# Written orders for the first and the last round of a two-layer-pair graph kernel

## The chip, the cores and the metric

The kernel runs on one core of one Trainium2 chip. The metric is the time of one launch in device microseconds. Its median over the runs before the change is 2038.09 us (2038.08 to 2040.69, three runs).

## What is computed

x is 32 sequences of 256 rows and 384 features, adj holds zeros and ones. Two graph blocks of two layers each follow one another, each with an outer residual and layer norm:

```python
for l in range(2):      # first block: layers 0 and 1 of the kernel
    u = (h W_left h^T / sqrt(D)) on and above the diagonal, (h W_right h^T / sqrt(D)) below
    e = exp(u * adj-sided mask) * adj
    h = relu(norm((e / sum(e)) @ (h @ W_lin.T + b)))
x = layernorm(x + h)
for l in range(2):      # second block: layers 2 and 3
    a = softmax(h h^T / sqrt(D)) * adj, each row divided by its sum
    ctx = upper(a) @ (h Wl.T + bl) + diag(a) * (h Ws.T + bs) + lower(a) @ (h Wr.T + br)
    h = relu(norm(ctx))
x = layernorm(x + h)
```

All in float32 accuracy: each operand of a product is split into a high and a low part, and the product is the sum of three matmul passes.

## The kernel before, in words

The 32 sequences are taken in 16 pairs of two streams (s = 0, 1). One round works on one pair through four layers, with every step a *stage*, written as stage/layer/stream/part: `project` (three tiles a layer in layers 0 and 1, two sides each, 18 matmuls of 256 columns), `value` and `value_left`, `value_self`, `value_right` (9 matmuls of 384 columns), `score`, `attend`, `shift` (subtracts the row maximum in layers 2 and 3), `mask`, `probs`, `context`, `merge`, `norm`, `resid`, `stats`, `finish`, `turn` (transposes h into hT for the next layer; `turn/in` splits the loaded x^T).

Every engine runs its queue in the order of a written list. `PROGRAMS` (L38) holds one round's order for PE, ACT, DVE and POOL; a word ending in "-" belongs to the pair of the round before, so that one pair's layers 2 and 3 overlap with the next pair's layers 0 and 1. `written_out` (L115) unrolls it for all 16 pairs: items of a pair that does not exist fall out, so the first round is the steady order without the words with "-", and at the very end only the words with "-" of pair 15 remain. Products of PE go into four banks in turn (`GEMM_AT`, k modulo 4): a product waits until the one four before it is freed, by DVE's `split_lo` (L738) or ACT's copy. `seed_` words are ACT copies (L605) that put the bias into a bank ahead of a value product.

The first round has to bring in the weights too: 12 matrices of three chunks each (192 KB a chunk). SP issues the loads, ACT casts each chunk to its high part (`chunk_hi`, L590), DVE subtracts for the low part (`chunk_lo`, L729) and raises `w_ready`. Chunks 0 to 11 have slots of their own, in `arena` and `x_mid`; chunks 12 to 35 reuse four slots of `x_mid` as a ring, so SP waits for the split of chunk n - 4 ahead of the load of chunk n. ACT and DVE split six chunks (`AHEAD`) before their program; the others are put in by `written_out` behind turns, projections and values, and ahead of the first stage that needs them (`WEIGHTS_BY`). PE waits for all chunks of the matrices that a stage reads: for the first projection six. SP's order is xT of stream 0, chunks 0 to 7, the first bias row, xT of stream 1, adj (three forms) of stream 0, `ln_cols`, chunks 8 to 11, adj of stream 1, the other bias rows (1344 KB), `ln_rows` (768 KB), chunks 12 to 35, x. `const_loaded` counts `ln_cols` and `ln_rows` together.

Lines to follow the rows by: L438 and L443 are `project`'s matmuls (with hT's high part, then its remainder), L391 those of values and scores, L525 of contexts, L494 of `shift`, L507 of `turn`; L624 is ACT's cast of xT, L747 DVE's remainder of it, L610 ACT's high part of a product, L668 and L662 the exp of layers 0 and 1 and of 2 and 3, L679 the cast of `probs`.

Of the kernel before, what the change touches and what calls it, by code (L numbers as in the profile page):

```python
# [91 lines left out]


def stage_of(word):

    stage, layer, stream, part = (word.rstrip("+-").split("/") + ["0"])[:4]
# [7 lines left out]
TAKES = {engine: [(ahead(word), stage_of(word)) for word in text.split()] for engine, text in PROGRAMS.items()}  # L104

NW = 12
CHUNKS = NW * KC
AHEAD = 2 * KC

# [5 lines left out]
def written_out(engine):  # L115

    chunks = list(range(AHEAD, CHUNKS)) if engine in ("act", "dve") else []
    out = []  # L120

    def split(n):
        out.extend((0, (WEIGHT, c, 0, 0)) for c in chunks[:n])
        del chunks[:n]
    for turn in range(-1, PAIRS + 1):
        for later, item in TAKES[engine]:
            i = turn + later
            if not 0 <= i < PAIRS:
                continue
            if i == 0:  # L130
                split(max(0, KC * WEIGHTS_BY.get(item[:2], 0) - (CHUNKS - len(chunks))))
            out.append((i, item))
            if i == 0 and item[0] in (TURN, PROJECT, VALUE):
                split(1 if item[0] != TURN and item[3] else 2)
    return out

# [28 lines left out]
def build(nc, x_d, xT_d, adj_d, adjT_d, side_d, w_d, bias_d, lncol_d, lnrow_d, out_d):  # L165
    ctx = ExitStack()
    with ctx:
# [82 lines left out]
        w_ready = sem("w_ready")  # L250
        const_loaded = sem("const_loaded")
        pool_const = sem("pool_const")
# [3 lines left out]
        seeded = sem("seeded")  # L256
        bias_loaded = sem("bias_loaded")
        gemm_filled = sem("gemm_filled")
# [54 lines left out]
        def _(sp):  # L313
# [21 lines left out]
            def load_chunk(n):  # L335
                at, use = slot(n)
                if use:
                    sp.wait_ge(w_ready, n - ring + 1)
                sp.dma_start(slots[at], w_d[n // KC, (n % KC) * P:(n % KC + 1) * P, :]).then_inc(w_loaded[at], 16)  # L339

            load_xT(0, 0)
            for n in range(8):
                load_chunk(n)
            sp.dma_start(bias_rows[:, 0:1, :], bias_d[0:1, :].partition_broadcast(P)).then_inc(bias_loaded, 16)
            load_xT(1, 0)
            load_adj(0, 0)
            sp.dma_start(ln_cols[:, :, :, :], lncol_d).then_inc(const_loaded, 16)
            for n in range(8, 12):
                load_chunk(n)
            load_adj(1, 0)  # L350
            sp.dma_start(bias_rows[:, 1:NBIAS, :], bias_d[1:NBIAS, :].partition_broadcast(P)).then_inc(bias_loaded, 16)
            sp.dma_start(ln_rows[:, :, :, :], lnrow_d.partition_broadcast(P)).then_inc(const_loaded, 16)
            for n in range(12, CHUNKS):
                load_chunk(n)
            for s in per:
                load_x(s, 0)
            for i in range(1, PAIRS):
# [15 lines left out]
        def _(pe):  # L373
# [55 lines left out]
            def project(i, item):  # L429
# [4 lines left out]
                for k in range(KC):  # L434
                    featured_hi(i, item, k)
                    for half, (to, w) in enumerate(sides):
                        for part, st in enumerate(weight(w, k, tile(g))):
                            nc.tensor.matmul(to, st, hT[s][:, 0, k, :], start=(k + half + part == 0), stop=False,  # L438
                                             skip_group_check=True)
# [123 lines left out]
            for i, item in PROGRAM["pe"]:  # L563
                stage, l, s, g = item
                if WEIGHTS_BY.get((stage, l), 0) > weights_here:
                    weights_here = WEIGHTS_BY[(stage, l)]
                    pe.wait_ge(w_ready, KC * weights_here)
                if stage == PROJECT:
# [17 lines left out]
        def _(act):  # L586
            def chunk_hi(n):
                at, use = slot(n)
                act.wait_ge(w_loaded[at], 16 * (use + 1))
                nc.scalar.copy(w_hi[:, n // KC, n % KC, :], slots[at]).then_inc(w_hi_done, 1)  # L590

# [6 lines left out]
            def seed(i, item):  # L598

                k = GEMM_AT[i, item]  # L600
                if i == 0:
                    act.wait_ge(bias_loaded, 16 if item[1] == 0 else 32)
                if k >= GEMM_BANKS:
# [13 lines left out]
            def turn(i, item):  # L617
# [11 lines left out]
                else:  # L629
                    act.wait_ge(const_loaded, 32)  # L630

# [10 lines left out]

            for n in range(AHEAD):
                chunk_hi(n)
            act.wait_ge(bits_set, 2)
# [58 lines left out]
        def _(dve):  # L704
# [22 lines left out]
            def chunk_lo(n):  # L727
                dve.wait_ge(w_hi_done, n + 1)
                vec.tensor_tensor(w_lo[:, n // KC, n % KC, :], slots[slot(n)[0]], w_hi[:, n // KC, n % KC, :],  # L729
                                  ALU.subtract).then_inc(w_ready, 1)  # L730

            for n in range(AHEAD):
                chunk_lo(n)

# [355 lines left out]
```

## Time and profile before

| | before |
|---|---|
| median of 3 runs | 2038.09 us |
| the profiled execution's own time | 2037.62 us |
| its span, first to last instruction | 2035.9 us |
| busy PE / DVE / ACT / POOL | 1997.6 / 1528.4 / 1082.4 / 204.7 us |
| DMA moved | 74.7 MB, mean 37 GB/s |
| chain that ended last | PE 94%, DVE 3%, ACT 1%, DMA 1% |

The profile is one execution, in us from its first instruction. A busy time is the sum of an engine's instructions; idle time stands with what ended it. The chain that ended last is followed back from the last instruction, each piece from what released it. "PEclk" is the clock granted to PE, as a share; where no event was recorded yet, as at the start, it reads 1.00, and the matmuls' own spacing shows the level.

### The profile page before, as it was taken

To read this page: it belongs to the slowest core of one execution; us is meant where nothing else is said; L and a number is where in the kernel's file an instruction comes from. 1 tells how busy PE (TensorE), PEld (TensorE's weight loads), DVE (VectorE), ACT (ScalarE), POOL (GpSimd) and SP (SyncE) were. 2 spreads that over 40 slices of the span, in tenths; PEclk is the share of its full clock that TensorE was granted. 3 is DMA by queue.
4 is the path that set the end of the run, shared out by engine and by line. 5 is a ranking of instruction groups with operands and counts; after the bars stand their busy time and mean duration, and the time that the engine had idled before them with its cause. 6 is when DMAs were issued, how large, how long until landed. Compare 5 with 4: busy or idle time off the path is not lost.

```text
span 2035.9 us, 36195 instructions
## 1 busy us (share of the span) xinstructions
PE 1997.6 (98%) x12996; PEld 1974.5 (97%) x12996; DVE 1528.4 (75%) x4398; ACT 1082.4 (53%) x2373; POOL 204.7 (10%) x425
## 2 busy tenths in 40 slices
PE   7999999999999999999999999999999999999996
PEld 6999999999999999999999999999999999999996
DVE  5867778687777777777677786777867777777776
ACT  4564654646455465555645556455464645546454
POOL 1001010010100101011010100101001010010100
PEclk9999999999999999999999999999999999999999
DMA  5210010101101011010010101001010110101100
GB/s 198 67 44 21 18 60 18 48 24 32 40 17 55 17 32 40 17 55 18 31 40 17 55 24 40 24 17 56 24 47 24 32 40 17 55 17 32 40 1 16
DMA packets 62255, 74.68 MB, mean 37 GB/s; under 512 B 3840, under 2 KB 61824, under 8 KB 61952
## 3 DMA queue, kind: packets, MB, share of 16 engines
q1 hardware_dynamic: 62080, 72.37, 11.1%
q8 instruction: 107, 1.75, 0.4%
q14 instruction: 68, 0.56, 0.1%
HBM read 59.77 MB, written 12.58 MB: 36 GB/s over the span
## 4 chain that ended last, share of the span: by engine, by line
PE 94%; DVE 3%; ACT 1%; DMA 1%; issue 1%; SPq 0%; POOL 0%; ACTq 0%; DVEq 0%; POOLq 0%
PE gemm_ps L391 47%; PE ctx_ps L525 17%; PE gemm_ps L438 12%; PE turn_ps L391 7%; PE gemm_ps L443 6%; PE turn_ps L507 3%; DMA x_mid<-w_dram 1%; DVE hT L750 1%; PE turn_ps L494 1%; ACT hT L628 1%; DVE small L841 0%; DVE w_lo L729 0%; DVE proj L738 0%; DVE arena L903 0%; SPq L339 0%
## 5 line engine op out<-in xcount | busy, mean ns | idle before, releaser
L391 PE MATMUL gemm_ps<-w_hi,hT 128*128 128x384 f32 x3072 | 845.2, 339 | 4.9 <-ACT gemm_ps L605 4.9
L391 PEld LDWEIGHTS gemm_ps<-w_hi,hT 128*128 128x128 f32 x3072 | 562.1, 188 | 7.1 <-ACT gemm_ps L605 6.1
L391 PE MATMUL gemm_ps<-w_lo,hT 128*128 128x384 f32 x1536 | 519.3, 338 | 0.0
L1031 POOL TENSOR_TENSOR small<-small,exps 128x2 f32<-128x2 f32 x192 | 142.2, 741 | 1742.3 <-DVE small L959 723.2
L525 PE MATMUL ctx_ps<-val,probsT 128*128 128x386 f32 x1344 | 311.5, 340 | 0.8 <-DVE probsT L795 0.6
L610 ACT CAST proj<-gemm_ps 128x512 fp32r<-128x512 f32 x192 | 112.7, 587 | 345.1 <-PE gemm_ps L443 345.1
L438 PE MATMUL gemm_ps<-hT,w_hi 128*128 128x256 f32 x1152 | 283.6, 283 | 6.4 <-ACT hT L624 6.4
L391 PEld LDWEIGHTS gemm_ps<-w_lo,hT 128*128 128x128 f32 x1536 | 289.0, 188 | 0.0
L438 PE MATMUL gemm_ps<-hT,w_lo 128*128 128x256 f32 x1152 | 283.3, 282 | 0.0
L605 ACT COPY gemm_ps<-bias_rows 128x384 f32<-128x384 f32 x512 | 240.5, 487 | 18.8 <-DVE val L738 17.8
L525 PEld LDWEIGHTS ctx_ps<-val,probsT 128*128 128x128 f32 x1344 | 239.3, 189 | 3.3 <-DVE probsT L795 1.0
L391 PE MATMUL gemm_ps<-proj,hT 128*128 128x384 f32 x1152 | 221.7, 341 | 5.4 <-ACT proj L610 4.6
L438 PEld LDWEIGHTS gemm_ps<-hT,w_hi 128*128 128x128 f32 x1152 | 218.4, 190 | 7.1 <-issue 7.1
L438 PEld LDWEIGHTS gemm_ps<-hT,w_lo 128*128 128x128 f32 x1152 | 218.2, 189 | 0.0
L610 ACT CAST val<-gemm_ps 128x384 fp32r<-128x384 f32 x256 | 123.0, 480 | 175.5 <-PE gemm_ps L391 175.2
L391 PEld LDWEIGHTS gemm_ps<-proj,hT 128*128 128x128 f32 x1152 | 201.9, 189 | 6.7 <-ACT proj L610 5.0
L738 DVE TENSOR_TENSOR val<-gemm_ps,val 128x384 fp32r<-128x384 f32 x256 | 138.8, 551 | 74.4 <-ACT val L610 71.0
L525 PE MATMUL ctx_ps<-val_r,probsT 128*128 128x386 f32 x576 | 175.7, 341 | 0.8 <-ACT val_r L610 0.8
L443 PE MATMUL gemm_ps<-hT,w_hi 128*128 128x256 f32 x1152 | 168.8, 282 | 0.0
L738 DVE TENSOR_TENSOR proj<-gemm_ps,proj 128x512 fp32r<-128x512 f32 x192 | 127.5, 683 | 39.9 <-ACT proj L610 39.1
L391 PE MATMUL turn_ps<-hT 128*128 128x256 f32 x1152 | 149.7, 284 | 3.2 <-DVE hT L750 3.2
L391 PEld LDWEIGHTS turn_ps<-hT 128*128 128x128 f32 x1152 | 144.6, 190 | 8.4 <-DVE hT L750 8.4
(95 smaller groups left out, 2684.0 us busy)
## 6 DMA issues: line engine op xcount, KB each, us to landing
x_in<-x_dram SPq DMA_DIRECT2D x32, 384.0 KB, 3.2
out_dram<-arena SPq DMA_DIRECT2D x32, 384.0 KB, 2.4
arena<-xT_dram SPq DMA_DIRECT2D x30, 384.0 KB, 3.2
adj<-adj_dram SPq DMA_DIRECT2D x32, 256.0 KB, 2.7
adjT<-adjT_dram SPq DMA_DIRECT2D x32, 256.0 KB, 3.1
sym<-side_dram SPq DMA_DIRECT2D x32, 256.0 KB, 3.7
x_mid<-w_dram SPq DMA_DIRECT2D x28, 192.0 KB, 2.5
arena<-w_dram SPq DMA_DIRECT2D x8, 192.0 KB, 4.5
```

The lines of the kernel that those rows point to most:

```text
L391: ins = nc.tensor.matmul(out, st, mv, start=(fresh and done == 0), stop=(done == len(first + last) - 1), skip_group_check=not fresh)
L438: nc.tensor.matmul(to, st, hT[s][:, 0, k, :], start=(k + half + part == 0), stop=False, skip_group_check=True)
L443: last = nc.tensor.matmul(to, w_hi[:, w, k, tile(g)], hT[s][:, 1, k, :], start=False, stop=(k == KC - 1), skip_group_check=True)
L494: last = nc.tensor.matmul(turn_ps[:, r * S:(r + 1) * S], ones[:, :], probsT[s][:, 0, 0:S], start=False, stop=True, skip_group_check=True)
L507: last = nc.tensor.transpose(turn_ps[:, c * S + r * P:c * S + (r + 1) * P], src[:, r, tile(c)], ident[:, :])
L525: last = nc.tensor.matmul(ctx_ps[:, r, 0:VW], probsT[s][:, p, tile(block)], buf[:, v, j, :], start=(p + v + m == 0), stop=(p == 1 and m == ...
L605: nc.scalar.copy(gemm_ps[k % GEMM_BANKS][:, 0:D], bias_rows[:, SEEDED[item[0]](item[1]), :])\
L610: nc.scalar.copy(dst, product_of(i, item)[:, 0:width]).then_inc(hi_done, 1)
L628: nc.scalar.copy(hi, turn_ps[:, 0:KC * S]).then_inc(turn_hi, 1)
L738: vec.tensor_tensor(lo, gemm_ps[k % GEMM_BANKS][:, 0:width], hi, ALU.subtract)\
L750: vec.tensor_tensor(lo, turn_ps[:, 0:KC * S], hi, ALU.subtract).then_inc(turn_free, 1)
L1031: gp.tensor_tensor(dst, src, exponent, ALU.pow).then_inc(pow_done, 1)
```

## The change

`FIRST` and `LAST` are orders of their own for the first and the last round, on PE, ACT, DVE and POOL, and `FIRST` for SP's loads too; the rounds between keep `PROGRAMS`. In `FIRST` the weight chunks have fixed places among the stages, `turn/in/0` stands first on ACT and DVE, the bias rows of later layers stand behind chunk 28 and `ln_rows` at the end of the loads. `CHUNK_ORDER` loads the first six chunks alternately from the two matrices that the first projection reads, and this projection waits for one chunk more (`w_ready`) ahead of each pair of its matmuls rather than for all six at once. `const_loaded` and `bias_loaded` become separate semaphores for each load. In `LAST` the last pair's `score/3/1` stands ahead of six values (three, `shift/3/1`, three) where it stood ahead of four, and its seeds stand ahead of the cast of `probs/3/1`.

```diff
+FIRST = {
+    "pe": """
+        project/0/0/1 project/0/0/2 project/0/0/0 value/0/0/1 score/0/0/0 value/0/0/0 score/0/0/1 project/0/1/1
+        project/0/1/0 context/0/0 value/0/1/0 project/0/1/2 value/0/1/1 turn/0/0 score/0/1/0 score/0/1/1
+        project/1/0/2 project/1/0/1 project/1/0/0 context/0/1 score/1/0/0 score/1/0/1 turn/0/1 value/1/0/1
+        value/1/0/0 project/1/1/0 context/1/0 project/1/1/1 project/1/1/2 value/1/1/0 value/1/1/1 score/1/1/0
+        turn/1/0 score/1/1/1 value_left/2/0/0 score/2/0 context/1/1 value_self/2/0/0 value_right/2/0/1 shift/2/0
+        value_left/2/0/1 value_right/2/0/0 value_self/2/0/1 turn/1/1 context/2/0 score/2/1 value_self/2/1/0
+        value_left/2/1/1 value_left/2/1/0 shift/2/1 value_self/2/1/1 turn/2/0 value_right/2/1/0
+        value_right/2/1/1 value_left/3/0/0 score/3/0 context/2/1 value_self/3/0/1 value_left/3/0/1 shift/3/0
+        value_right/3/0/1 value_right/3/0/0
+    """,
+    "act": """
+        turn/in/0 weight/0 weight/1 weight/2 weight/3 weight/4 weight/5 weight/6 project/0/0/1 weight/7 weight/8
+        weight/9 turn/in/1 weight/10 seed_value/0/0/1 project/0/0/2 weight/11 project/0/0/0 weight/12
+        value/0/0/1 seed_value/0/0/0 weight/13 weight/14 weight/15 weight/16 value/0/0/0 weight/17 attend/0/0
+        weight/18 weight/19 project/0/1/1 seed_value/0/1/0 weight/20 seed_value/0/1/1 weight/21 project/0/1/0
+        weight/22 value/0/1/0 weight/23 norm/0/0 weight/24 project/0/1/2 weight/25 turn/0/0 value/0/1/1
+        weight/26 attend/0/1 project/1/0/2 weight/27 project/1/0/1 weight/28 weight/29 project/1/0/0 weight/30
+        weight/31 weight/32 seed_value/1/0/1 norm/0/1 weight/33 attend/1/0 seed_value/1/0/0 turn/0/1 value/1/0/1
+        weight/34 value/1/0/0 weight/35 project/1/1/0 seed_value/1/1/1 seed_value/1/1/0 project/1/1/1
+        project/1/1/2 value/1/1/1 value/1/1/0 finish/1/0 turn/1/0 seed_value_left/2/0/0 attend/1/1
+        seed_value_left/2/0/1 seed_value_right/2/0/1 value_left/2/0/0 seed_value_self/2/0/0 score/2/0
+        value_right/2/0/1 attend/2/0 seed_value_right/2/0/0 value_self/2/0/0
+    """,
+    "dve": """
+        turn/in/0 weight/0 weight/1 weight/2 weight/3 weight/4 weight/5 weight/6 weight/7 weight/8 weight/9
+        project/0/0/1 weight/10 project/0/0/2 weight/11 project/0/0/0 weight/12 weight/13 weight/14 score/0/0/0
+        value/0/0/1 weight/15 turn/in/1 score/0/0/1 weight/16 weight/17 attend/0/0 value/0/0/0 weight/18
+        weight/19 project/0/1/1 weight/20 context/0/0 weight/21 norm/0/0 weight/22 project/0/1/0 weight/23
+        project/0/1/2 weight/24 value/0/1/0 score/0/1/0 weight/25 turn/0/0 value/0/1/1 score/0/1/1 weight/26
+        attend/0/1 weight/27 project/1/0/2 project/1/0/1 weight/28 weight/29 project/1/0/0 context/0/1 weight/30
+        norm/0/1 score/1/0/0 weight/31 score/1/0/1 weight/32 attend/1/0 weight/33 turn/0/1 value/1/0/1
+        value/1/0/0 weight/34 weight/35 project/1/1/0 context/1/0 norm/1/0 resid/1/0 stats/1/0 project/1/1/1
+        project/1/1/2 finish/1/0 value/1/1/1 value/1/1/0 score/1/1/0 turn/1/0 score/1/1/1 attend/1/1
+        value_left/2/0/0 score/2/0 context/1/1 norm/1/1 resid/1/1 stats/1/1 mask/2/0
+    """,
+    "pool": """
+        context/0/0 context/0/1 context/1/0 stats/1/0 mask/2/0 context/1/1 mask/2/1
+    """,
+    "sp": """
+        xT/0 weight/0 weight/1 weight/2 weight/3 weight/4 weight/5 bias/0 weight/6 weight/7 weight/8 weight/9
+        xT/1 weight/10 weight/11 adj/0 weight/12 weight/13 weight/14 weight/15 weight/16 weight/17 weight/18
+        weight/19 adj/1 columns/0 weight/20 x/1 weight/21 weight/22 weight/23 weight/24 weight/25 weight/26
+        weight/27 weight/28 bias/1 weight/29 weight/30 weight/31 weight/32 weight/33 weight/34 x/0 weight/35
+        rows/0
+    """,
+}
...
+LAST = {
+    "pe": """
...
+        value_left/3/0/0 value_self/3/0/0 value_right/3/0/1 turn/2/1 value_self/3/0/1 context/3/0 score/3/1
+        value_right/3/1/0 value_right/3/1/1 value_left/3/1/0 shift/3/1 value_self/3/1/1 value_left/3/1/1
+        value_self/3/1/0 context/3/1
+    """,
...
+        value_right/3/0/1 value_self/3/0/0 probs/3/0 turn/2/1 seed_value_right/3/1/0 value_self/3/0/1
+        seed_value_right/3/1/1 seed_value_left/3/1/0 value_right/3/1/0 score/3/1 value_right/3/1/1
+        seed_value_self/3/1/1 seed_value_left/3/1/1 attend/3/1 seed_value_self/3/1/0 probs/3/1 value_left/3/1/0
+        value_left/3/1/1 value_self/3/1/1 value_self/3/1/0 finish/3/0 finish/3/1
+    """,
...
+        value_right/3/0/0 mask/3/0 value_left/3/0/0 value_right/3/0/1 probs/3/0 turn/2/1 merge/3/0 score/3/1
+        value_right/3/1/0 norm/3/0 value_right/3/1/1 mask/3/1 resid/3/0 value_left/3/1/0 value_left/3/1/1
+        probs/3/1 stats/3/0 merge/3/1 norm/3/1 resid/3/1 stats/3/1
+    """,
...
-AHEAD = 2 * KC
+
+CHUNK_ORDER = [3, 0, 4, 1, 5, 2] + list(range(6, CHUNKS))
...
+    out = [(0, item) for _, item in words(FIRST[engine])]
+    for turn in range(1, PAIRS - 1):
+        out += [(turn + later, item) for later, item in TAKES[engine]]
+    return out + [(PAIRS - 1 + later, item) for later, item in words(LAST[engine])]
...
                 at, use = slot(n)
                 if use:
                     sp.wait_ge(w_ready, n - ring + 1)
-                sp.dma_start(slots[at], w_d[n // KC, (n % KC) * P:(n % KC + 1) * P, :]).then_inc(w_loaded[at], 16)
-
-            load_xT(0, 0)
-            for n in range(8):
-                load_chunk(n)
-            sp.dma_start(bias_rows[:, 0:1, :], bias_d[0:1, :].partition_broadcast(P)).then_inc(bias_loaded, 16)
-            load_xT(1, 0)
-            load_adj(0, 0)
-            sp.dma_start(ln_cols[:, :, :, :], lncol_d).then_inc(const_loaded, 16)
-            for n in range(8, 12):
-                load_chunk(n)
-            load_adj(1, 0)
-            sp.dma_start(bias_rows[:, 1:NBIAS, :], bias_d[1:NBIAS, :].partition_broadcast(P)).then_inc(bias_loaded, 16)
-            sp.dma_start(ln_rows[:, :, :, :], lnrow_d.partition_broadcast(P)).then_inc(const_loaded, 16)
-            for n in range(12, CHUNKS):
-                load_chunk(n)
-            for s in per:
-                load_x(s, 0)
+                w, k = divmod(CHUNK_ORDER[n], KC)
+                sp.dma_start(slots[at], w_d[w, k * P:(k + 1) * P, :]).then_inc(w_loaded[at], 16)
+
+            for word in FIRST["sp"].split():
...
                     featured_hi(i, item, k)
                     for half, (to, w) in enumerate(sides):
+                        if (i, item) == PROGRAM["pe"][0]:
+                            pe.wait_ge(w_ready, 2 * k + half + 1)
                         for part, st in enumerate(weight(w, k, tile(g))):
...
                     weights_here = WEIGHTS_BY[(stage, l)]
-                    pe.wait_ge(w_ready, KC * weights_here)
+                    if (i, item) != PROGRAM["pe"][0]:
+                        pe.wait_ge(w_ready, KC * weights_here)
...
                 if i == 0:
-                    act.wait_ge(bias_loaded, 16 if item[1] == 0 else 32)
+                    act.wait_ge(bias_loaded[min(item[1], 1)], 16)
...
-                    act.wait_ge(const_loaded, 32)
+                    act.wait_ge(cols_loaded, 16)
...
-            for n in range(AHEAD):
-                chunk_hi(n)
...
-                    dve.wait_ge(const_loaded, 32)
+                    dve.wait_ge(rows_loaded, 16)
```

## Rows read from the trace of the kernel before

**Rows 1.** The page: each engine's busy us, share of span, instructions.

```profile
PE 1997.6 (98%) x12996; PEld 1974.5 (97%) x12996; DVE 1528.4 (75%) x4398; ACT 1082.4 (53%) x2373; POOL 204.7 (10%) x425
```

**Rows 2.** Busy time by stretch: length, engines, PEclk, DMA share, GB/s.

```profile
0.00:91.00 91.00, 73.92 (x457) 69.79 (x458) 62.02 (x162) 44.76 (x96) 7.74 (x23) 0.98 0.44 143
10.00:15.00 5.00, 4.74 (x22) 4.77 (x23) 1.90 (x3) 1.47 (x4) 0.00 (x0) 1.00 1.04 351
25.00:30.00 5.00, 3.56 (x12) 3.28 (x13) 3.19 (x7) 3.21 (x7) 0.00 (x0) 0.66 0.24 62
100.00:1900.00 1800.00, 1796.34 (x11734) 1780.28 (x11734) 1360.09 (x3927) 966.72 (x2123) 181.25 (x373) 1.00 0.11 33
2007.60:2036.00 28.40, 10.98 (x56) 9.23 (x55) 16.93 (x50) 7.85 (x17) 2.77 (x5) 0.83 0.07 28
```

**Rows 3.** Shift matmuls (L494) in 85:140 and 1820:2015; first and last start.

```profile
L494 PE MATMUL turn_ps<-probsT,ones x6: 276/277/278, 91.0 to 125.7; 128*128 128x256 f32 x6
...
L494 PE MATMUL turn_ps<-probsT,ones x16: 276/278/358, 1834.2 to 2010.1; 128*128 128x256 f32 x16
```

**Rows 4.** What PE waited for in 0 to 130: us, times, longest.

```profile
PE gemm_ps L438 <- ACT hT L624: 6.4, 1, 6.4
PE gemm_ps L391 <- ACT proj L610: 4.6, 1, 4.6
PE gemm_ps L391 <- ACT gemm_ps L605: 1.9, 1, 1.9
```

**Rows 5.** Timeline 0 to 30: start, duration, engine, line, operation, idle before.

```profile
9.29 0.83 ACT L624 CAST hT<-x_in 128x768 fp32r<-128x768 f32 x1
9.41 0.56 DVE L729 TENSOR_TENSOR w_lo<-arena,w_hi 128x384 fp32r<-128x384 f32 x1 [0.56 <-ACT w_hi L590]
...
10.14 0.96 DVE L747 TENSOR_TENSOR hT<-x_in,hT 128x768 fp32r<-128x768 f32 x1 [0.17 <-ACT hT L624]
...
10.26 0.55 PE L438 MATMUL gemm_ps<-hT,w_hi 128*128 128x256 f32 x1 [6.40 <-ACT hT L624]
...
12.95 1.48 PE L443 MATMUL gemm_ps<-hT,w_hi 128*128 128x256 f32 x6
...
20.92 0.87 PE L391 MATMUL gemm_ps<-proj,hT 128*128 128x384 f32 x4
...
25.39 0.51 ACT L590 CAST w_hi<-x_mid 128x384 fp32r<-128x384 f32 x1 [3.38 <-DMA x_mid<-w_dram]
...
26.44 3.89 PE L391 MATMUL gemm_ps<-proj,hT 128*128 128x384 f32 x12 [4.65 <-ACT proj L610]
```

**Rows 6.** Chain that ended last, 1900 on: PE at full clock; start, us.

```profile
1911.36 1.42 PE gemm_ps L438 x12
1912.77 0.72 PE gemm_ps L443 x6
...
1915.63 1.57 PE gemm_ps L391 x9
...
1925.27 2.13 PE ctx_ps L525 x12
```

**Rows 7.** DMA issues (us to landing) at 0.8 and 13.7, and L339 landings.

```profile
x_in<-xT_dram SPq DMA_DIRECT2D x1, 384.0 KB, 3.6
...
bias_rows<-bias_dram SPq DMA_DIRECT2D x1, 1344.0 KB, 9.3
...
DMA to landing us min/median/max: 2.2/2.7/8.3
```

**Rows 8.** The same chain, from the last pair's score on.

```profile
2005.43 2.17 PE turn_ps L391 x18
...
2010.52 0.54 ACT scores L662
...
2012.63 0.83 ACT probsT L679
...
2019.70 3.42 PE ctx_ps L525 x18
```

More of the change, by code:

```diff
@@ L94, in stage_of @@
 def stage_of(word):
-    stage, layer, stream, part = (word.rstrip("+-").split("/") + ["0"])[:4]
+    stage, layer, stream, part = (word.rstrip("+-").split("/") + ["0"] * 2)[:4]
     return stage, -1 if layer == "in" else int(layer), int(stream), int(part)
@@ L101, in ahead, with words @@
     return {"+": 1, "-": -1}.get(word[-1], 0)
-TAKES = {engine: [(ahead(word), stage_of(word)) for word in text.split()] for engine, text in PROGRAMS.items()}
+def words(text):
+    return [(ahead(word), stage_of(word)) for word in text.split()]
+TAKES = {engine: words(text) for engine, text in PROGRAMS.items()}
 NW = 12
 CHUNKS = NW * KC
-AHEAD = 2 * KC
+CHUNK_ORDER = [3, 0, 4, 1, 5, 2] + list(range(6, CHUNKS))
 WEIGHTS_BY = {(PROJECT, 0): 2, (VALUE, 0): 3, (PROJECT, 1): 5, (VALUE, 1): 6,
@@ L115, in written_out @@
 def written_out(engine):
[L119 to L135, printed above, removed]
+    out = [(0, item) for _, item in words(FIRST[engine])]
+    for turn in range(1, PAIRS - 1):
+        out += [(turn + later, item) for later, item in TAKES[engine]]
+    return out + [(PAIRS - 1 + later, item) for later, item in words(LAST[engine])]
 PROGRAM = {engine: written_out(engine) for engine in TAKES}
@@ L250, in build @@
         w_ready = sem("w_ready")
-        const_loaded = sem("const_loaded")
+        cols_loaded = sem("cols_loaded")
+        rows_loaded = sem("rows_loaded")
         pool_const = sem("pool_const")
@@ L256, in build @@
         seeded = sem("seeded")
-        bias_loaded = sem("bias_loaded")
+        bias_loaded = [sem(f"bias_loaded{n}") for n in range(2)]
         gemm_filled = sem("gemm_filled")
@@ L338, in load_chunk @@
                     sp.wait_ge(w_ready, n - ring + 1)
-                sp.dma_start(slots[at], w_d[n // KC, (n % KC) * P:(n % KC + 1) * P, :]).then_inc(w_loaded[at], 16)
-            load_xT(0, 0)
-            for n in range(8):
-                load_chunk(n)
-            sp.dma_start(bias_rows[:, 0:1, :], bias_d[0:1, :].partition_broadcast(P)).then_inc(bias_loaded, 16)
-            load_xT(1, 0)
-            load_adj(0, 0)
-            sp.dma_start(ln_cols[:, :, :, :], lncol_d).then_inc(const_loaded, 16)
-            for n in range(8, 12):
-                load_chunk(n)
-            load_adj(1, 0)
-            sp.dma_start(bias_rows[:, 1:NBIAS, :], bias_d[1:NBIAS, :].partition_broadcast(P)).then_inc(bias_loaded, 16)
-            sp.dma_start(ln_rows[:, :, :, :], lnrow_d.partition_broadcast(P)).then_inc(const_loaded, 16)
-            for n in range(12, CHUNKS):
-                load_chunk(n)
-            for s in per:
-                load_x(s, 0)
+                w, k = divmod(CHUNK_ORDER[n], KC)
+                sp.dma_start(slots[at], w_d[w, k * P:(k + 1) * P, :]).then_inc(w_loaded[at], 16)
+            for word in FIRST["sp"].split():
+                what, n = word.split("/")
+                n = int(n)
+                if what == WEIGHT:
+                    load_chunk(n)
+                elif what == "xT":
+                    load_xT(n, 0)
+                elif what == "x":
+                    load_x(n, 0)
+                elif what == "adj":
+                    load_adj(n, 0)
+                elif what == "bias":
+                    rows = slice(0, 1) if n == 0 else slice(1, NBIAS)
+                    sp.dma_start(bias_rows[:, rows, :], bias_d[rows, :].partition_broadcast(P)).then_inc(bias_loaded[n], 16)
+                elif what == "columns":
+                    sp.dma_start(ln_cols[:, :, :, :], lncol_d).then_inc(cols_loaded, 16)
+                elif what == "rows":
+                    sp.dma_start(ln_rows[:, :, :, :], lnrow_d.partition_broadcast(P)).then_inc(rows_loaded, 16)
             for i in range(1, PAIRS):
@@ L589, in chunk_hi @@
                 act.wait_ge(w_loaded[at], 16 * (use + 1))
-                nc.scalar.copy(w_hi[:, n // KC, n % KC, :], slots[at]).then_inc(w_hi_done, 1)
+                w, k = divmod(CHUNK_ORDER[n], KC)
+                nc.scalar.copy(w_hi[:, w, k, :], slots[at]).then_inc(w_hi_done, 1)
             def product_of(i, item):
@@ L728, in chunk_lo @@
                 dve.wait_ge(w_hi_done, n + 1)
-                vec.tensor_tensor(w_lo[:, n // KC, n % KC, :], slots[slot(n)[0]], w_hi[:, n // KC, n % KC, :],
+                w, k = divmod(CHUNK_ORDER[n], KC)
+                vec.tensor_tensor(w_lo[:, w, k, :], slots[slot(n)[0]], w_hi[:, w, k, :],
                                   ALU.subtract).then_inc(w_ready, 1)
-            for n in range(AHEAD):
-                chunk_lo(n)
             def split_lo(i, item, hi, lo, width=BANK):
```

56 lines of the change are left out of this document (added).

## The prediction

> **What bounds the kernel now.** I read the profile in this order. First the page: PE is busy for 98% of the span [rows 1]. Then the busy time by stretch: from 100 to 1900 us PE works 1796 of 1800 us, while between 0 and 91 us it works 73.9 and in the last 28.4 us only 11.0 [rows 2]. So the middle is a full PE, and everything that can be won without removing a matmul lies at the two ends. The change leaves the fourteen rounds between the first and the last as they are (the same texts are written out), so I look for nothing there. Third, the length of one round: the first matmul of `shift/2/0` starts at 91.0 in the first round, and the same one fourteen rounds later at 1834.2 [rows 3]; that is (1834.2 - 91.0) / 14 = 124.5 us a round.
>
> **What the first round loses.** A projection costs 1.42 + 0.72 = 2.14 us of a full PE, a value or an attention score 1.57, a context 2.13 [rows 6]. Ahead of `shift/2/0` of pair 0, PE has 12 projections (25.7), 8 values, 8 scores and one `value_self` (17 x 1.57 = 26.7), 4 contexts (8.5), 3 turns and one convolution score (about 4.2; the score is 2.17 [rows 8]), in all 65 us. It gets there at 91.0, so 26 us are lost. By place:
> - PE's first product starts at 10.26, having waited for ACT's cast of hT [rows 4, 5]. That cast was queued behind six weight casts, though xT had landed 3.6 us after its issue at 0.80, at 4.4 [rows 7].
> - It then runs at the lower of the clock's two levels (1.2 GHz): six matmuls of 256 columns take 1.48 [rows 5], against 0.72 at 2.4 GHz [rows 6], a modelled tail aside about 0.213 against 0.119 each. At 16.0 the matmuls become fast, which is 5.7 us after PE began. The first three projections are through at 19.3, that is 19.3 - 6.4 = 12.9 us lost.
> - The score of 20.9 breaks off at about 21.8 and goes on at 26.44, with a wait of 4.6 us for ACT's cast of `proj` [rows 4, 5]. That cast did not lack its product; it stood behind a weight cast that started at 25.39 [rows 5], whose chunk had taken 8.3 us to land, the longest of all [rows 7]. Ahead of that chunk in the queue lay the 1344 KB of biases (9.3 us to landing) and the 768 KB of norm rows. After this idle time the clock falls to 1.2 GHz until about 29.6 (the stretch 25 to 30 at 0.66) [rows 2], which costs 1.7 us more.
> - Then 1.9 us for a bank seeded late [rows 4], again behind a weight cast, and about 3.7 us in short waits up to 91.
>
> **The change, head.** (1) xT's cast now comes first on ACT and its remainder first on DVE. xT is there at 4.4, so 0.83 [rows 5] of ACT lead to 5.3 and 0.96 of DVE to 6.3, both while chunks are still landing (ACT's first weight cast is therefore late by some 0.5, and DVE's splits, 0.56 each, by 1.4). The first seven transfers are the same ones in the same order, and the sixth chunk's split ended at 9.41 + 0.56 = 9.97 [rows 5]; ACT and DVE have caught up by then, so I keep 9.97. (2) PE takes the product chunk by chunk, each time two matmuls as a chunk is ready, from about 6.9. After the last chunk two matmuls and the six with hT's remainder are left, 8 x 0.213 = 1.7: the first product ends at 11.7 where it ended at 14.1. (3) If the clock rises at 16.0 as now, the second product takes 18 x 0.213 = 3.84, to 15.5, and the third 0.5 slow and the rest fast, to 17.9; 17.9 - 6.4 = 11.5 us lost in place of 12.9. If the rise comes a product earlier, because the chunk-wise work counts, the third ends at 16.4 (10.0 lost); if it comes a product later, at 19.3 (12.9, no gain). I take 16.0, the only place the trace shows, and keep 10.0 and 12.9.
>
> The Trainium skill (TensorE: Matmul & The Clock Gate, Part 1) says that the array's clock is gated down by default and released only by sustained activity. By that rule the gaps between chunks would not warm PE and the time would be that of the late rise, 1.4 us above my sum; the trace agrees in so far as the rise came only 5.7 us after unbroken work began.
>
> (4) The loads. Biases for later layers (1344 KB) go behind chunk 28, the norm rows (768 KB) to the end, and xT of stream 1 and adj of stream 0 stay ahead of chunk 12. At 351 GB/s [rows 2] the 2.1 MB moved are 6 us of queue that no longer stand before chunks 12 to 15. I walked the queues with these durations: chunk 8 is split at about 13.9, which lets chunk 12 start, and it lands behind adj at about 17.3; ACT wants it at 17.8. Chunk 16 is the first one ACT waits for (22.6 against 21.3), and what stands behind it, the cast of `value/0/0/0`, is not needed before the context at 27.9. The first attention then runs: scores end on DVE at 25.0, exp 25.6, masked and cast 27.1, while PE has `project/0/1/1` and `project/0/1/0` until 27.9. So the 4.6, the 1.7 of slow clock and the 1.9 go: 8.2 us. (5) The moved loads are late next. The biases are issued at about 36.9 (chunk 24 split), 1.4 MB take 3.9 us at 351 GB/s and 2.2 of the shortest landing [rows 7], so they are in at 43, wanted at 48; chunk 29, right behind, lands at 43.5 and ACT wants it at about 44. The norm rows are issued at about 53 behind x/0 and chunk 35 and land near 59, wanted by DVE at 60. All three margins are thin but positive. (6) The short waits: `turn/0/1` waits about 0.9 for its norm, `turn/1/0` about 0.7 for the layer-1 chain (9 us of PE stand between context and turn, before and after); of the 3.7 I keep 3.2, since the same DVE work is pressed into fewer microseconds. Lower bound 2, upper bound 7 (as if one stall like the removed one came back). The six waits for `w_ready` have all of PE's queue behind them; I set nothing for them, since PE has nothing else that is ready, and 2 us at most, if each costs a third of one.
> Head: 26 - (11.5 + 3.2) = 11.3 at most by this sum; rounding in my own 65 us is about 0.3, so 11.0. The split `const_loaded` and `bias_loaded` semaphores only let each reader wait for its own load; included.
>
> **The change, tail.** Today `score/3/1` of the last pair runs at 2005.43 to 2007.60 [rows 8], followed by four values. The chain after it is row maximum, exp, shift, exp (ACT at 2010.52), mask, `probs` cast (2012.63 + 0.83), then two values which ACT seeds only now, and the last context from 2019.70, 3.42 long. PE works 11.0 of those 28.4 us [rows 2]. In the new order two more values stand behind the score, so the score ends 2 x 1.585 = 3.2 earlier, T = 2004.4. Behind it: three values (4.75), shift (0.23), three values (4.75), and all are seeded ahead of the `probs` cast. Beside that: row maximum waits about 1.0 for DVE's `merge/3/0`, hidden because the shift stands behind three values; exp (0.54) at T + 5.0 to 5.6, mask (1.55, between today's exp and cast) to 7.1, cast to 8.0 [rows 8] and the two left values' casts to 9.0. So PE's own queue ends last: T + 9.7, plus 3.2 of context, T + 12.95 = 2017.4 in place of 2023.13. That is 5.7; the 12.8 us behind the context (merge, norm, residual, statistics, store) are the same. A tail bound by bank releases instead of PE would give 3.5, no wait at all 6.3. New orders inside the last round can move waits of 0.2 to 1 us either way. I take 5.5.
>
> **Sum.** Own time of the profiled execution 2037.6 (span 2035.9); less 11.0 and 5.5 is 2021.1. The median of the runs shown is 0.5 above the profiled one: 2021.6.
>
> **The rivals.**
> - A late clock and thin margins lost: the clock rises one product later (+1.4) and one of the moved loads holds ACT or DVE (biases or norm rows, up to 3 us). For it: the margins in (5) are 1 to 5 us on an estimated transfer. Against: PE has banks of filler. Time: 2021.6 + 1.4 + 3 = 2026.
> - Only one end works: the head's new order blocks ACT or DVE behind a chunk as today's does, half of 11 is lost, time 2027; or the tail is bound by its chain of DVE and ACT steps, 3.5 in place of 5.5, time 2023.6.
> - Early clock: 2021.6 - 1.5 = 2020, and with the best short waits 2019.
> - The chunk-wise wait does nothing, as where hT or chunk 5 ends last anyway: the product ends at 14.1, time 2024.
> - Slower: the ring of four slots decides. Chunk n + 4 waits for the split of chunk n, and the new order puts chunks 12 to 35 ahead of `project/1/1/0` (about 57 us), six trips of the ring from about 14. A trip of t us makes them ready at 14 + 6t, which does no harm up to 7.2 us. The two ends' gain of 16.5 is used up from t = (43 + 16.5) / 6 = 9.9; at 10.5 the time is 2041. The median landing is 2.7, with 1.1 of split 3.8 a trip; the worst, 8.3 + 1.1 = 9.4, came only with 2.1 MB in front [rows 7]. So it decides only if every trip were worse than the worst one seen.
>
> **How the numbers follow.** Forecast with its own range 2018.5 to 2024.5: 0.62. Late clock with a lost margin or one end missing (2024.5 to 2028): 0.20. Earlier clock or fewer waits (2016 to 2018.5): 0.10. In between, up to no change: 0.03 beyond 2028 yet faster. Slower: 0.03. No change, as where both ends fill up again with new waits: 0.02. The range 2017.5 to 2027 leaves out about 2 in 10. What a measurement of this kernel can tell from no change is about 0.2%, 4 us; the gain is four times that.
>
> **What would show it.** PE's first matmul of the first product near 7 us, the product's end near 11.7, the second product's matmuls still at 0.21 spacing until about 16; no wait of PE for `proj` above 1 us before 60; the first `shift` at 91.0 - 11.0 = 80 and the next rounds 124.5 apart; the last context starting some 9.7 us behind the last score. Wrong would be: a PE wait of several us behind a weight cast on ACT, a clock of 0.5 after 20 us, waits for `rows_loaded` on DVE near 59, or a last context that waits for ACT or DVE.

## The result, and the profile after

The changed kernel takes 2018.26 us (2017.74 to 2018.68, four runs) against 2038.44 before in the same comparison: a ratio of 0.9897 (0.9885 to 0.9910). On the 2038.09 that the forecast started from, the ratio gives 2017.1: 21 us less where 16.5 were forecast, and 0.4 below the range's lower end of 2017.5 (the bare median lies 0.8 above that end). The profiled execution took 2018.5 us, and its span is 19.1 us shorter than the one before. The page's span and its row of the engines, which answers to [rows 1]:

```profile
span 2016.8 us, 36197 instructions
...
PE 1992.4 (99%) x12996; PEld 1973.2 (98%) x12996; DVE 1529.2 (76%) x4398; ACT 1082.1 (54%) x2373; POOL 203.7 (10%) x425
```

PE is at 99%; it has the same 12996 matmuls. By stretch, as in [rows 2]:

```profile
0.00:80.00 80.00, 73.81 (x479) 72.26 (x480) 64.17 (x168) 46.01 (x99) 7.29 (x23) 1.00 0.51 163
100.00:1900.00 1800.00, 1796.25 (x11744) 1780.22 (x11743) 1365.12 (x3940) 962.98 (x2112) 181.02 (x370) 1.00 0.11 33
1991.10:2016.80 25.70, 12.92 (x75) 12.60 (x73) 18.21 (x55) 8.71 (x19) 3.76 (x6) 0.81 0.08 31
```

The middle is what it was (1796 of 1800 us). The matmul of `shift` that [rows 3] follow is L613 now; its first one in rounds 1, 2 and 15:

```profile
L613 PE MATMUL turn_ps<-probsT,ones x6: 276/278/282, 79.5 to 112.2; 128*128 128x256 f32 x6
...
L613 PE MATMUL turn_ps<-probsT,ones x4: 276/277/278, 201.9 to 220.9; 128*128 128x256 f32 x4
...
L613 PE MATMUL turn_ps<-probsT,ones x6: 276/277/278, 1820.5 to 1855.2; 128*128 128x256 f32 x6
```

and the second round's before (L494):

```profile
L494 PE MATMUL turn_ps<-probsT,ones x2: 276/277/278, 215.5 to 215.6; 128*128 128x256 f32 x2
```

From the second to the fifteenth round it is 13 rounds of 124.5 us, as before. The start of such a `shift` can serve as an anchor, a point at which two kernels are compared. The first round's, 79.5 against 91.0, misleads: `FIRST` puts two more values (3.2 us) ahead of that shift, so that the next distance is 122.4, with 1.1 us of waits in it, and not 124.5. The second round's anchor stands behind the same work in both kernels and says 215.5 - 201.9 = 13.6 us for the head. The span shrank by 19.1, so 5.5 are the tail's. Of PE's waits in the first 125 us, whose longest three [rows 4] show, these are left, the second of them for the zeros of the four idle matmuls at the very start:

```profile
PE gemm_ps L557 <- DVE w_lo L849: 4.3, 1, 4.3
PE gemm_ps L678 <- DVE hT L837: 1.8, 1, 1.8
PE turn_ps L626 <- DVE x_mid L983: 0.9, 1, 0.9
```

The start (timeline; against [rows 5]):

```profile
4.38 1.28 ACT L745 ACT_TABLE_LOAD   x1 [4.38 <-DMA x_in<-xT_dram]
...
5.67 0.83 ACT L745 CAST hT<-x_in 128x768 fp32r<-128x768 f32 x1
6.41 2.77 ACT L711 CAST w_hi<-arena 128x384 fp32r<-128x384 f32 x6
6.61 0.96 DVE L864 TENSOR_TENSOR hT<-x_in,hT 128x768 fp32r<-128x768 f32 x1 [4.65 <-ACT hT L745]
...
7.48 2.90 DVE L849 TENSOR_TENSOR w_lo<-arena,w_hi 128x384 fp32r<-128x384 f32 x6
...
8.18 0.55 PE L557 MATMUL gemm_ps<-hT,w_hi 128*128 128x256 f32 x1 [4.33 <-DVE w_lo L849]
...
11.05 1.48 PE L562 MATMUL gemm_ps<-hT,w_hi 128*128 128x256 f32 x6
...
14.40 0.87 PE L562 MATMUL gemm_ps<-hT,w_hi 128*128 128x256 f32 x6
...
16.54 0.88 PE L562 MATMUL gemm_ps<-hT,w_hi 128*128 128x256 f32 x6
```

xT's cast did not start at 4.38, where xT was there: ACT first loads its function table, 1.28 us. So PE begins at 8.18 rather than 6.9. The last chunk is split at 10.38, the second product's first matmul starts at 12.3 (in the kernel before, at 14.2). The six matmuls of L562 take 1.48 in the first product and 0.87 in the second; the spacing turned from 0.21 to 0.12 at 13.8, not at 16.0. The matmul behind the third projection starts at 17.3, where it started at 19.3. From 8.18 to 50.8 the trace counts PE as busy throughout.

The end (chain that ended last; against [rows 8]):

```profile
1988.97 2.15 PE turn_ps L508 x18
1991.12 4.75 PE gemm_ps L508 x27
1995.87 0.23 PE turn_ps L613 x2
1996.10 4.75 PE gemm_ps L508 x27
2000.85 3.19 PE ctx_ps L644 x18
```

The last score ends at 1991.12 and the last context starts 9.73 later, 9.7 in the forecast, and takes 3.19 where it took 3.42 behind a wait.

### The profile page after: what moved, and what is told of

It is laid out like the page before. It is cut to its first block, busy times and chain, and to the rows that moved or that the text cites. A ratio compares the mean times of both kernels' runs of the same rounds, so it can differ in the third digit from the quotient of the medians.

```text
span 2016.8 us, 36197 instructions
## 1 busy us (share of the span) xinstructions
PE 1992.4 (99%) x12996; PEld 1973.2 (98%) x12996; DVE 1529.2 (76%) x4398; ACT 1082.1 (54%) x2373; POOL 203.7 (10%) x425
## 4 chain that ended last, share of the span: by engine, by line
PE 96%; DVE 2%; ACT 1%; issue 0%; DMA 0%; POOL 0%; DVEq 0%; ACTq 0%; POOLq 0%
PE gemm_ps L508 48%; PE ctx_ps L644 17%; PE gemm_ps L557 13%; PE turn_ps L508 7%; PE gemm_ps L562 7%; PE turn_ps L626 3%; PE turn_ps L613 1%; DVE hT L867 1%; ACT hT L749 1%; DVE small L958 0%; DVE arena L1020 0%; DVE arena L995 0%; DVE arena L1009 0%; DMA x_in<-xT_dram 0%; DVE small L962 0%
## 5 line engine op out<-in xcount | busy, mean ns | idle before, releaser
L508 PEld LDWEIGHTS gemm_ps<-proj,hT 128*128 128x128 f32 x1152 | 200.6, 188 | 0.2
L562 PE MATMUL gemm_ps<-hT,w_hi 128*128 128x256 f32 x1152 | 168.8, 282 | 0.0
```

The costliest lines, as they stand in the source:

```text
L508: ins = nc.tensor.matmul(out, st, mv, start=(fresh and done == 0), stop=(done == len(first + last) - 1), skip_group_check=not fresh)
L562: last = nc.tensor.matmul(to, w_hi[:, w, k, tile(g)], hT[s][:, 1, k, :], start=False, stop=(k == KC - 1), skip_group_check=True)
```

## The experiments

Apart from the medians, each is read at the second round's first `shift`, the anchor, behind which all are alike up to the last round (before 215.5, after 201.9). An anchor comes from one execution, and executions differ: the kernel with only the last round new has the old first round and its anchor at 217.0, and the changed kernel's head stands at 201.6 and 200.8 in two more profiles. Differences of about 1 us between two anchors therefore say little.

**The two ends apart.** The first round alone (the last as before), and the last alone. The edit of the first:

```diff
-    for turn in range(1, PAIRS - 1):
-        out += [(turn + later, item) for later, item in TAKES[engine]]
-    return out + [(PAIRS - 1 + later, item) for later, item in words(LAST[engine])]
+    for turn in range(1, PAIRS + 1):
+        out += [(turn + later, item) for later, item in TAKES[engine] if turn + later < PAIRS]
+    return out
```

> The first round's new orders and loads alone, the end as before. My account by place: rounds two and later run 13.6 us ahead after the change (shift of the second round at 201.9 against 215.5), so 2024.5 here and the last context still 15.5 us behind the last score. The rival, that the new end also profits from the new head or the other way round: a time off by over 1 us from before minus 13.6.

> The last round's new orders alone, the first as before. My account: 5.4 us less than before (2033), the last context 12.9 us behind the last score in place of 15.5, the head unchanged. The rival (the orders inside the last round matter too, not only the two values moved behind the score): the sum of this run's gain and that of the first round alone differs from 19 to 20 us by over 1 us.

Measured: 2024.32 us for the first round alone (ratio 0.9933, 0.9918 to 0.9948) and 2033.33 for the last alone (0.9971, 0.9962 to 0.9980). The gains, 14.4 and 5.4 us against the 2038.73 of that comparison, add up to 19.8 for the two together, against 20.2 between the medians of the full change; no gain that passes between the ends shows.

**The chunk-wise wait.**

```diff
-                            pe.wait_ge(w_ready, 2 * k + half + 1)
+                            pe.wait_ge(w_ready, 2 * KC)
```

> The changed kernel, but the first projection waits for all six chunks. Theory: the chunk-wise wait is worth what PE does before the last chunk's split ends at about 10.4, some 2 us (first matmul 10.4 in place of 8.2, first product's end 14.2 in place of 12.5): 2020. Rival, the clock: with the chunk-wise work PE is busy earlier and the clock rises earlier (13.9 against 16.0), so it is worth up to 3.5 us. Second rival: nothing, because the bound is the last chunk: 2018.3.

2020.75 us (0.9912, 0.9898 to 0.9927), 2.5 above the changed kernel, anchor 204.0, that is 2.1 later. Its first product waits until the last split:

```profile
10.44 0.55 PE L557 MATMUL gemm_ps<-hT,w_hi 128*128 128x256 f32 x1 [6.58 <-DVE w_lo L849]
```

That is the theory's size: PE starts 2.26 later. The clock turned at about 14.9 here, 1.1 later than in the first profile, but single executions of one kernel differ by more (below), so a share of the clock in it is neither shown nor excluded.

**The long loads, put back in the new kernel and moved in the old one.** In the first, `bias/1 rows/0` stand behind `adj/0` in `FIRST["sp"]`; in the second only these two loads of the kernel before move:

```diff
-            sp.dma_start(bias_rows[:, 1:NBIAS, :], bias_d[1:NBIAS, :].partition_broadcast(P)).then_inc(bias_loaded, 16)
-            sp.dma_start(ln_rows[:, :, :, :], lnrow_d.partition_broadcast(P)).then_inc(const_loaded, 16)
             for n in range(12, CHUNKS):
                 load_chunk(n)
+                if n == 18:
+                    sp.dma_start(bias_rows[:, 1:NBIAS, :], bias_d[1:NBIAS, :].partition_broadcast(P)).then_inc(bias_loaded, 16)
+                if n == 30:
+                    sp.dma_start(ln_rows[:, :, :, :], lnrow_d.partition_broadcast(P)).then_inc(rows_loaded, 16)
```

> The changed kernel with the 1344 KB of biases and the 768 KB of norm rows back ahead of chunk 12. Theory of the moved loads: ACT waits about 5.5 us for chunk 12, the seed of value/0/0/0 stands behind it, PE stops for 4 to 5 us near 20 and then runs 3 us at the low clock: 2018.3 + 4 to 7. Rival: the new places of the casts hide it, under 1.5 us.

> The kernel before, with nothing changed but the two long loads: 1344 KB of biases behind chunk 18, 768 KB of norm rows behind chunk 30. Prediction's account: the stall of 4.6 us, the 3 us of low clock behind it (1.7) and the late seed (1.9) go, 8.2 us: 2030. Rival: the stall's place is taken by another wait behind a weight cast (as the old order has casts ahead of product casts), so only 2 to 5 us: 2034.

Put back: 2024.59 us (0.9931, 0.9915 to 0.9948), anchor 207.7, 5.8 later than the changed kernel's 201.9, within the 4 to 7 that were expected. The stall is near its place (timeline):

```profile
23.40 0.69 PE L507 MATMUL gemm_ps<-w_hi,hT 128*128 128x384 f32 x1 [3.52 <-ACT gemm_ps L725]
```

It is 3.5 us, and the granted clock stays at the low level from 22.4 to 29.2 behind it, which costs another 2.9; the clock's first rise came earlier here and gave back 0.7.

Moved in the old kernel: 2034.8 us (0.9981, 0.9972 to 0.9991), anchor 212.1, so 3.4 us won and not the 8.2 of the forecast. The 4.6 shrank to 1.2, but the late seed grew from 1.9 to 3.2 (PE's waits to 215):

```profile
PE gemm_ps L394 <- ACT gemm_ps L608: 3.2, 1, 3.2
...
PE gemm_ps L394 <- ACT proj L613: 1.2, 1, 1.2
```

The rival holds: another wait behind a weight cast takes a large part of what was removed.

**The written order of the first round.** One kernel takes the old order of stages *and* the old rule for the weight splits from the seventh chunk on (start, loads and last round stay new; the long loads stand behind chunks 18 and 30). The other keeps the new order of stages and of loads and puts the splits back alone; its edit:

```diff
-    out = [(0, item) for _, item in words(FIRST[engine])]
+    out = []
+    chunks = []
...
+    for _, item in words(FIRST[engine]):
+        if item[0] == WEIGHT:
+            if item[1] < 2 * KC:
+                out.append((0, item))
+                chunks = list(range(2 * KC, CHUNKS))
+                if item[1] == 2 * KC - 1:
+                    split(2)
+            continue
+        if chunks:
+            split(max(0, KC * WEIGHTS_BY.get(item[:2], 0) - (CHUNKS - len(chunks))))
+        out.append((0, item))
+        if chunks and item[0] in (TURN, PROJECT, VALUE):
+            split(1 if item[0] != TURN and item[3] else 2)
```

> The changed kernel with the first round's stages and later weight splits in the old order (chunk-wise start, xT first, moved loads and the last round stay). It prices the written order of stages. My new account of the miss: short waits of PE between 19 and 215 us shrank by 3.5 us where 0.5 was forecast; if that is the written order's doing, 2018.3 + 3 to 4 = 2022. Rival: the short waits vanish with the stalls and loads by themselves, 2018.3 + under 1.

> The changed kernel with its new order of stages and loads, but the weight splits from the seventh chunk on back at the places of the old rule (behind turns, projections and values, and ahead of the first need). The old middle as a whole cost 8.7 us. If it was the splits' places on ACT and DVE (casts of chunks ahead of casts of products), 2024 to 2027 here; if it was the order of the stages themselves, under 2019.5.

Old stages and old splits: 2026.95 us (0.9939, 0.9922 to 0.9955), anchor 210.6. The written order, stages and splits together, is thus worth 8.7 us of the head's 13.6, over twice what was expected even then. The rest is the loads' 3.4 and the new start's 1.5 (212.1 with the loads alone, 210.6 with the start as well), each read from one execution. PE's waits behind the start, up to 215:

```profile
PE gemm_ps L526 <- ACT gemm_ps L744: 1.9, 1, 1.9
...
PE gemm_ps L526 <- ACT proj L749: 1.2, 1, 1.2
PE gemm_ps L526 <- issue: 0.8, 2, 0.5
PE turn_ps L644 <- DVE x_mid L1001: 0.6, 1, 0.6
PE ctx_ps L662 <- DVE probsT L930: 0.5, 2, 0.3
PE turn_ps L526 <- DVE hT L885: 0.4, 2, 0.2
PE ctx_ps L662 <- DVE val L873: 0.2, 1, 0.2
PE gemm_ps L526 <- DVE proj L873: 0.2, 1, 0.2
```

They are 5.8 us against the 1.1 of the changed kernel. Its matmuls also ran 3.4 us at the low clock behind the stall (28.0 to 31.4 by the granted clock), which costs 1.7, and its third projection was through 0.2 us later. These three (4.7, 1.7, 0.2) give 6.6 of the 8.7. The other 2.1 fit what a stop of PE costs beyond its listed idle time. In the kernel before (timeline):

```profile
31.57 0.68 PE L391 MATMUL gemm_ps<-w_hi,hT 128*128 128x384 f32 x3
34.14 0.45 PE L391 MATMUL gemm_ps<-w_hi,hT 128*128 128x384 f32 x1 [1.89 <-ACT gemm_ps L605]
34.43 0.34 PE L391 MATMUL gemm_ps<-w_lo,hT 128*128 128x384 f32 x1
34.60 0.34 PE L391 MATMUL gemm_ps<-w_hi,hT 128*128 128x384 f32 x1
```

The first matmul behind this stop is 0.29 us ahead of the next, where 0.17 is usual, and the last one ahead of it counts as busy for 0.16 beyond the point where a next one would have started. With some 0.2 to 0.3 a stop, nine more stops than in the changed kernel (11 in the list, 2 there) are about 2 us, as an estimate.

New stages and old splits: 2036.29 us (0.9986, 0.9976 to 0.9995), anchor 219.8, 17.9 later than the changed kernel, 4.3 later than the kernel before and 9 us beyond the upper end of what was expected. ACT's wait for chunks to land, 10 to 90 us, in this kernel

```profile
ACT w_hi L729 <- DMA x_mid<-w_dram: 15.2, 9, 2.9
```

and in the changed one

```profile
ACT w_hi L711 <- DMA x_mid<-w_dram: 5.3, 7, 1.2
```

and what PE waited for there:

```profile
PE turn_ps L644 <- ACT arena L753: 4.6, 2, 2.6
...
PE gemm_ps L526 <- DVE proj L873: 3.4, 1, 3.4
PE gemm_ps L526 <- ACT gemm_ps L744: 2.9, 1, 2.9
```

PE's waits behind the start are 12.2 us against 1.1, and behind three of them the granted clock was at its low level (24.7 to 28.1, 62.3 to 65.7, 82.7 to 86.1), which costs 5 us; with the 11.1 of waits that is 16 of the 17.9. The late splits also delay the loads, since each load into the ring waits for a split: the last chunk is issued at 68.15 where it was 51.33, and DVE, whose norm stands ahead of the `proj` that PE waits for, waits for the norm rows too:

```profile
DVE small L976 <- DMA ln_rows<-lnrow_dram: 0.9, 1, 0.9
```

So with the old places of the splits the new order of stages is a loss. These stages and these splits, and the loads written for them, work only together. Where ACT takes a cast whose chunk of the ring has not landed, it holds up to 2.9 us; in the changed kernel no such wait exceeds 1.2, and the 5.3 us of them fall where PE has other work.

**Can the start be better?** The table load looks like 1.3 us to win, DVE's remainder of xT like 1, and the low clock like 1 to 2. The edits, in this order: the table loaded early by a copy of one element, four splits ahead of xT's remainder on DVE, twelve idle matmuls on zeros:

```diff
+            act.wait_ge(bits_set, 1)
+            nc.scalar.copy(small[0][:, 46:47], hT[1][:, 0, 0, 0:1])
             act.wait_ge(bits_set, 2)
...
-        turn/in/0 weight/0 weight/1 weight/2 weight/3 weight/4 weight/5
+        weight/0 weight/1 weight/2 weight/3 turn/in/0 weight/4 weight/5
...
             last.then_inc(bits_set, 1)
+            for _ in range(12):
+                nc.tensor.matmul(gemm_ps[0][:, :], zeros[:, 0:P], zeros[:, 0:BANK], start=True, stop=True)
```

> The changed kernel plus a one-element copy on ACT ahead of its wait for xT, so that the table load of 1.28 us, which now stands at 4.38 between xT's landing and its cast, runs at about 1.8. If it is on the path, the first matmul comes at about 6.9 instead of 8.2; the first product then ends by the last chunk (split at 9.97 in place of 10.4), 0.5 us earlier: 2017.7, up to 2017 if the clock rises earlier with it. Rival: no change, if the chunks' landing bounds.

> As the one with the early table load, and DVE splits four chunks before it takes xT's remainder (0.96 us), which PE needs only at the end of the first product. First matmul at about 5.9; the last chunk's split still near 10. If the last chunk bounds, no more than the other one (2017.7); if PE's earlier work brings an earlier clock, another 0.5 to 1 less.

> The changed kernel again, on the chip of the three that follow, as their base: 2018.3, the second round's shift at 202 to 203. It also tells how far the clock's rise moves between executions: 13.9 in the first profile, 12.5 to 16.0 in those of the other kernels.

> The changed kernel plus twelve idle matmuls of 512 columns on zeros, at the start, in the 4.3 us in which PE waits for the first chunk. If PE's work before 8.2 lets the clock rise earlier, the first two products run at 2.4 GHz: 0.75 us at the first one's end (8 matmuls x 0.094) and 0.6 at the second (2.74 against 2.14), so 1 to 2 us less: 2016.8. Rival: the clock rises where it did, or the extra matmuls run past the first chunk and delay it by 0.9: 2018.3 to 2019.

> The same twelve matmuls with the early table load. With the clock already up, the first product should end by the last chunk's split (about 10.4) plus 8 x 0.119 = 11.3; if the table load is hidden by that split too, the same as with the matmuls alone, 2016.8; if not, 0.5 less.

| kernel | median us | ratio, 95% | first matmul | first product's L562 | anchor |
|---|---|---|---|---|---|
| changed, first comparison | 2018.26 | 0.9897 (0.9885 to 0.9910) | 8.18 | 11.05 | 201.9 |
| changed, again | 2018.42 | 0.9896 (0.9882 to 0.9911) | 8.10 | 10.97 | 200.8 |
| table early | 2018.56 | 0.9901 (0.9887 to 0.9916) | 6.84 | 11.04 | 202.7 |
| table early, four splits first | 2019.96 | 0.9908 (0.9894 to 0.9923) | 6.41 | 10.34 | 202.7 |
| twelve idle matmuls | 2018.23 | 0.9895 (0.9881 to 0.9910) | 8.08 | 10.68 | 200.6 |
| idle matmuls and table early | 2018.52 | 0.9897 (0.9881 to 0.9914) | 8.18 (behind the idle ones) | 9.60 | 200.9 |

None beats the changed kernel. With the table early PE starts 1.3 us sooner, but its last chunk is split no sooner (10.4 in both), as the rival had it. With four splits first as well the median is 1.4 us higher, where 0.5 to 1 less or nothing was expected; no longer wait of PE shows for it. With the idle matmuls alone the clock is up from the first product, but in the repeated changed kernel it rose at 11.1 by itself, and the two anchors are 0.2 apart. With idle matmuls and the early table the first product's end does come early, and the gain is lost behind it (timeline of that kernel):

```profile
9.60 0.87 PE L562 MATMUL gemm_ps<-hT,w_hi 128*128 128x256 f32 x6
...
13.52 0.84 ACT L747 CAST hT<-x_in 128x768 fp32r<-128x768 f32 x1 [0.54 <-DMA x_in<-xT_dram]
...
14.67 0.47 ACT L728 COPY gemm_ps<-bias_rows 128x384 f32<-128x384 f32 x1
...
15.24 0.41 PE L508 MATMUL gemm_ps<-w_hi,hT 128*128 128x384 f32 x1 [0.50 <-issue]
```

The value product needs its seed, and this seed stands on ACT behind xT of stream 1, whose cast at 13.52 waited for its landing. Behind the bounds removed at the start stood the next load.

## Why the prediction was wrong, point by point

**The sum.** The direction, the two places and the order of their sizes held; the range was missed by 0.4 us. The head gave 13.6 us in the two traces, and 14.4 by the medians of the first round alone, where 11.0 were forecast. The traces' 19.1 us alone would have put the time at 2019.0, inside the range. The rest is between executions: the forecast set the median 0.5 above the traced execution, while the kernel before's median lies 0.8 above its traced one in this comparison and the changed kernel's 0.3 below; the medians differ by 20.2 us, the ratio makes it 21.

**The step that failed is the one on the short waits, (6).** It put 3.7 us of short waits into the old first round and kept 3.2 of them, "since the same DVE work is pressed into fewer microseconds". From the first matmul behind the third projection to the second round's shift the old kernel takes 215.5 - 19.3 = 196.2 us and the new one 201.9 - 17.3 = 184.6. Of these 11.6 us the forecast had 8.2 (stall, slow clock, seed) and 0.5 of short waits, so about 3.4 of short waits went. The listed ones shrank from 2.6 us to 1.1, and eight fewer stops of PE, at 0.2 to 0.3 us each beyond their listed idle time, are about 2 more (an estimate, from the rows above). Only 0.9 at `turn/1/1` and 0.2 at a score are left; the 0.9 forecast for `turn/0/1` and the 0.7 for `turn/1/0` were 0.1 and nothing. The walk through the queues had named just these 1.6 us, and the term was set at twice that. The start gave 19.3 - 17.3 = 2.0 for 1.4. The losses by place add to 24.8 where the sum took 26, which, less the 0.3 for rounding, gave back 0.9: 2.9 + 0.6 - 0.9 = 2.6, the head's difference.

**Step (4) had the right amount in the wrong place.** The stall, the slow clock behind it and the late seed did go, 8.2 us. But I credited them to the two moved loads. Those alone bring 3.4 in the old order; it takes the written order to keep the waits from moving on. In the new order, putting them back costs 5.8. A gain that two edits need together belongs to neither. The order of stages, which I had priced at nearly nothing by itself, is worth 8.7 with its splits; with the old ones the whole head is 4.3 slower than before.

**Steps (1) to (3)** were right by 0.6 us and wrong inside. xT was there at 4.4, but the table load stood in front of its cast; the first product was through at 12.3 for 11.7. The clock rose at 13.8 for 16.0, which gave back 1.1 on the second product (2.8 us long, forecast 3.84) and some more on the third. The rule of the Trainium skill quoted there (TensorE: Matmul & The Clock Gate, Part 1), a gate released by sustained activity, would by the prediction's reading have put the time above its sum. No late rise came: the kernel that waits for all six chunks and works without gaps from 10.44 turned fast at about 14.9, the chunk-wise ones between 11.1 and 15.4.

**Step (5)**: no wait for biases or norm rows shows; the margins held. **The slower rival** needed a ring trip of 9.9 us, and priced a trip as landing and split, 3.8 us. It left out what stands ahead of a split in its queue. From chunk 12's issue to chunk 35's split the changed kernel takes 14.7 to 58.1, six trips of 7.2 us, just the length that the prediction called harmless; with the splits misplaced it is 14.3 to 74.5, trips of 10.0 with a median landing of only 3.2, and 17.9 us are lost, nearly all that the change gains. The danger lay in the order of the queue, not in the transfers' speed.

**The tail** was right in its steps: 9.73 from score to context for 9.7, 5.5 us for 5.5.

## What to carry to other kernels

In a kernel whose engines take written queues, price a pair of edits (loads and the places of their casts) as a pair, and test each alone: when what a stall waits for is removed, the stall can move, as here, to the next instruction that stands behind a load. If a walk through the queues finds cover for a wait, believe it or name what breaks it; do not add a margin to the likeliest value, only to the range. And compare ends at a point behind which both kernels do the same work, not at the first event of the same name.

## What the runs showed of the hardware

ACT's automatic table load (1.28 us) ran at 0.80 in the kernel before, ahead of the wait for its first chunk, and at 4.38 after, behind the wait for xT. The new program has two waits ahead of its first cast where the old one had one; that this moves the load is likely and was not tried by itself. In the kernel with the early copy, which has one wait ahead of it, the load is back at 0.80.

The clock's rise at the start moved from execution to execution. In the profiles whose first matmul came at 8.1 to 8.2 and had no idle matmuls ahead, the spacing turned at 11.1 and 13.8 (the same kernel), 12.2, 13.1, 14.3 and 14.5. The Trainium skill (TensorE: Matmul & The Clock Gate, Part 1) says that the activity monitor runs free of the kernel's start, so that the turn varies from run to run, by about half a microsecond either way. That it varies, these profiles bear out; the 2.7 us between the two of one kernel are more than the page's spread. The prediction had taken one profile's place as likeliest.

The old tail can fall to the low clock too, as it did in one of three profiles. PE worked only 11.0 of its 28.4 us [rows 2], and in the kernel with only the loads moved the granted clock is 0.50 from 2014 to 2022, and the chain shows its last value and its last context slow:

```profile
2011.01 2.09 PE gemm_ps L394 x9
...
2014.04 3.26 PE gemm_ps L394 x9
...
2018.06 5.53 PE ctx_ps L528 x18
```

against 1.87, 1.86 and 3.42 before, 3.7 us in all; that execution took 2038.1 where its median is 2034.8, and its runs reach from 2032.5 to 2038.1. The eleven profiles with the new last round show 3.18 or 3.19 for that context each time. That the new tail did not fall in any of them is seen, that its fuller PE is the reason is only likely.
